# A recommendation tower on eight cores: the second layer's weight split is moved behind chunk 0's first layer

**Trace summary.** The page is one execution under the profiler, slowest core; times in us unless marked ns, Lnnn a source line. Parts: engine busy times, 40 slices in busy tenths (PEclk is TensorE's granted clock), DMA queues, the critical chain, the costliest instruction groups (busy, mean ns, idle before and its releaser), DMA issues.

```text
span 119.6 us, 1249 instructions; the slowest of 8 cores (117.1 to 119.6 us)
## 1 busy us (share of the span) xinstructions
PE 95.8 (80%) x311; PEld 56.8 (47%) x311; DVE 83.1 (69%) x85; ACT 60.7 (51%) x73; POOL 58.5 (49%) x40
## 2 busy tenths in 40 slices
PE   0000006989998999999999999999999999799891
PEld 0000003354463654555845666458676668567640
DVE  0603457027309979997698999998799999994402
ACT  0005441059159744295959980947985568530400
POOL 2487878777100000039509661299846739960000
PEclk9999999999999999999999999999999999999959
DMA  0999933820000000000000000000000000000000
GB/s 6 170 275 333 311 100 81 316 8 6 6 0 0 3 0 0 0 3 5 0 0 0 0 0 0 0 0 0 5 3 0 0 0 0 3 0 0 5 0 0
DMA packets 2217, 4.90 MB, mean 41 GB/s; under 512 B 801, under 2 KB 1186, under 8 KB 2082
## 3 DMA queue, kind: packets, MB, share of 16 engines
q1 hardware_dynamic: 1426, 4.65, 13.2%
q0 software_dynamic: 640, 0.17, 1.9%
q10 hardware_dynamic: 144, 0.00, 0.1%
HBM read 4.82 MB, written 0.00 MB: 40 GB/s over the span
## 4 chain that ended last, share of the span: by engine, by line
PE 57%; DVE 11%; issue 9%; ACT 7%; DMA 7%; POOLq 3%; POOL 2%; SPq 1%; DVEq 0%; ACTq 0%
PE banks L517 29%; DMA x<-in_split 7%; PE banks L531 5%; PE banks L527 5%; PE banks L528 5%; PE banks L561 5%; PE banks L509 4%; POOLq L112 3%; DVE raw L447 3%; DVE w_low L408 3%; PE banks L615 3%; ACT banks L317 2%; ACT high L314 2%; DVE whole L442 2%; POOL low L280 2%
## 5 line engine op out<-in xcount | busy, mean ns | idle before, releaser
L280 POOL TENSOR_TENSOR low<-raw,high 128x1024 fp32r<-128x1024 f32 x14 | 36.8, 2644 | 39.4 <-ACT high L314 39.4
L517 PE MATMUL banks<-whole,w_whole 128*128 128x512 f32 (+1 forms) x92 | 41.6, 593 | 0.5 <-DVE whole L442 0.5
L314 ACT ACTIVATE high<-raw 128x1024 fp32r<-128x1024 f32 x24 | 25.3, 1057 | 17.4 <-DVE raw L447 16.9
L442 DVE TENSOR_TENSOR whole<-x,banks 128x1024 f32<-128x1024 f32 (+2 forms) x20 | 23.2, 1188 | 12.7 <-ACT banks L317 6.8
L447 DVE TENSOR_TENSOR raw<-x,banks 128x1024 f32<-128x1024 f32 x24 | 28.3, 1210 | 0.7 <-ACT banks L317 0.7
L517 PEld LDWEIGHTS banks<-whole,w_whole 128*128 128x128 f32 (+1 forms) x92 | 17.2, 189 | 18.3 <-issue 17.3
L273 POOL DMA_INDIRECT emb<-in_tables,rows x20 | 21.0, 1052 | 7.7 <-issue 5.1
L527 PE MATMUL banks<-high,w_high 128*128 128x512 f32 x48 | 22.3, 465 | 0.0
L561 PE MATMUL banks<-w_whole,ident 120*128 120x512 f32 x6 | 5.5, 1083 | 18.9 <-DVE w_low L408 18.9
L528 PE MATMUL banks<-high,w_low 128*128 128x512 f32 x48 | 19.0, 395 | 0.0
L317 ACT ACTIVATE banks<-banks,small 32x512 f32<-32x512 f32 (+1 forms) x24 | 15.5, 647 | 4.9 <-PE banks L517 3.2
(11 more groups left out here) (46 smaller groups left out, 46.9 us busy)
## 6 DMA issues: line engine op xcount, KB each, us to landing
x<-in_split SPq DMA_DIRECT2D x1, 1024.0 KB
wt<-in_wt SPq DMA_DIRECT2D x2, 512.0 KB
w_whole<-in_whole SPq DMA_DIRECT2D x1, 768.0 KB
x<-in_split SPq DMA_DIRECT2D x1, 512.0 KB, 7.9
w_whole<-in_w SPq DMA_DIRECT2D x1, 420.0 KB, 5.6
w_rev<-in_w_rev SPq DMA_DIRECT2D x1, 420.0 KB, 7.3
emb<-in_tables,rows POOLq DMA_INDIRECT x20
w_whole<-in_whole SPq DMA_DIRECT2D x1, 256.0 KB
```

The lines of the kernel that those rows point to most:

```text
L280: pool.tensor_tensor(low[0:m, n % PART_SLOTS, 0:u], raw[0:m, n % RAW_SLOTS, 0:u], high[0:m, n % PART_SLOTS, 0:u], ALU.subtract).then_inc(l ...
L314: act.activation(high[0:m, n % PART_SLOTS, 0:u], raw[0:m, n % RAW_SLOTS, 0:u], ACT.Copy).then_inc(high_ready, 1)
L442: nc.vector.tensor_tensor(whole[0:m, k % WHOLE_SLOTS, 0:u], lhs, rhs, ALU.mult).then_inc(whole_ready, 1)
L517: ins = nc.tensor.matmul(z_sum, w_whole[0:m, WHOLE_AT[layer, t], :], whole[0:m, k % WHOLE_SLOTS, u], start=(start and u == 0), stop=(stop ...
```

**Timings so far.**

| what | value |
|---|---|
| time, median of 3 runs | 121.81 us (121.6 to 122.43) |
| the profiled execution | 121.24 us |
| its span on the slowest core (core 5) | 119.6 us |
| spans of cores 0 to 7 | 119.0, 117.2, 117.3, 119.5, 118.4, 119.6, 117.1, 119.4 us |
| mean granted clock of cores 0 to 7 | 0.986, 1.0, 1.0, 0.986, 1.0, 0.986, 1.0, 0.979 |
| TensorE matmul busy (PE) | 95.8 us, 80% |
| VectorE busy (DVE) | 83.1 us, 69% |
| ScalarE busy (ACT) | 60.7 us, 51% |
| GpSimd busy (POOL) | 58.5 us, 49% |
| PE busy, 37.0 to 82.7 us | 45.55 of 45.70 us |
| gathers (L273), mean of one | 1.05 us |
| layouts laid by ScalarE (L306), mean of one | 1.03 us |

**Reference program.**

```python
e = jnp.stack([tbl_0[ids[:, 0]], ..., tbl_38[ids[:, 38]]], axis=1)   # (512, 39, 16)
x0 = xk = e
for idx, (W, b) in enumerate(params):                 # W: (39, 39 or 64, 128)
    z = jnp.einsum('bhd,bkd,hks->bsd', x0, xk, W) + b[None, :, None]
    z = jax.nn.relu(z)
    if idx != n_layers - 1:
        half = z.shape[1] // 2
        xk = z[:, :half, :]
        direct.append(z[:, half:, :])
    else:
        direct.append(z)
logit = jnp.sum(jnp.concatenate(direct, axis=1), axis=-1)
...
h = jnp.concatenate([logit, dense_ctx], axis=1)
h = jnp.maximum(h @ W_top1 + b_top1, 0.0)
h = jnp.maximum(h @ W_top2 + b_top2, 0.0)
y = h @ W_top3
```

**Patch.** Layer 2's two weight loads are issued once chunk 0's gathers have landed. Layer 2's split is placed after chunk 0's five layouts on ScalarE, and after chunk 0's layer-0 products on VectorE. Warm-up and layer 1 wait for the first split only; layer 2 waits for the second. The warm-up has five matmuls instead of three. In the instruction records each of these is two passes.

```diff
-WARM_UP, FILL = 3, 11
+WARM_UP, FILL = 5, 11
...
-            for layer in (1, 2):
+            def weights(layer):
                 sp.dma_start(w_split[:, SPLIT_ENDS[layer - 1]:SPLIT_ENDS[layer], :], A[f"split{layer}"]).then_inc(split_in[layer], 16)
-            for layer in (1, 2):
-                if WHOLE_ENDS[layer] > WHOLE_ENDS[layer - 1]:
-                    sp.dma_start(w_whole[:, WHOLE_ENDS[layer - 1]:WHOLE_ENDS[layer], :], A[f"whole{layer}"]).then_inc(whole_in[layer], 16)
+                sp.dma_start(w_whole[:, WHOLE_ENDS[layer - 1]:WHOLE_ENDS[layer], :], A[f"whole{layer}"]).then_inc(whole_in[layer], 16)
+
+            weights(1)
             sp.wait_ge(gathered[0], 16 * GATHERS)
+            weights(2)
...
-            for layer in (1, 2):
-                split_weights(layer)
+            split_weights(1)
             act.wait_ge(small_in, 16)
             emb_high_part(0)
             for n in range(PAIRS):
                 lay(0, 1 + n)
+
+            split_weights(2)
...
-            for layer in (1, 2):
+
+            def split_weights(layer):
                 part = slice(SPLIT_ENDS[layer - 1], SPLIT_ENDS[layer])
                 dve.wait_ge(w_high_ready, layer)
                 nc.vector.tensor_tensor(w_low[:, part, :], w_split[:, part, :], w_high[:, part, :], ALU.subtract).then_inc(w_low_ready, 1)
...
+            split_weights(1)
             turn(0)
             for n, x in enumerate(ORDER):
+                if n == ENDS[0]:
+
+                    split_weights(2)
                 if n == TURN_AHEAD:
                     turn(1)
...
                     elif s == 2:
                         pe.wait_ge(whole_in[1], 16)
-                        pe.wait_ge(w_low_ready, 2)
+                        pe.wait_ge(w_low_ready, 1)
...
                     elif s == 4:
-                        if WHOLE_ENDS[2] > WHOLE_ENDS[1]:
-                            pe.wait_ge(whole_in[2], 16)
+                        pe.wait_ge(whole_in[2], 16)
+                        pe.wait_ge(w_low_ready, 2)
...
             pe.wait_ge(w0_ready, 1)
-
-            pe.wait_ge(w_low_ready, 2)
+            pe.wait_ge(w_low_ready, 1)
             for _ in range(WARM_UP):
                 keep_busy()
```

**Forecast.** Until the spread, core 5 was bound by a chain of gates, then by a nearly always busy TensorE. An earlier spread, capped by chunk 1's gathers at 1.7 to 2.7 us, was taken as 2.0 us: 119.8 us, range 118.6 to 121.8.

**After the run.** Slower: a run takes 2.4% more time than it did.

| what | before | after |
|---|---|---|
| time, median of 6 runs each | 121.91 us (121.15 to 122.43) | 124.89 us (123.95 to 132.81) |
| ratio to before | | 1.0236, 95% interval 1.0169 to 1.0302 |
| the profiled execution | 121.24 us | 123.95 us |
| its spans, cores 0 to 3 | 119.0, 117.2, 117.3, 119.5 us | 117.8, 116.2, 118.6, 117.0 us |
| its spans, cores 4 to 7 | 118.4, 119.6, 117.1, 119.4 us | 122.1, 122.3, 121.6, 122.1 us |

The change made the kernel slower by 2.4%, and the cores fall in two groups: layer 1 starts 1.2 to 2.6 us earlier on cores 0 to 3 and 1.1 to 2.4 us later on cores 4 to 7.

A forecast was written before the change was run, and what follows sets the result against it.

The forecast's parts named there:

- The gate: Kernel start, core 5: warm-up waits for the second weight split; starting behind the first begins the spread 2 to 3 us earlier.
- The extra warm-up passes: TensorE before chunk 0's spread: ten passes instead of six, done by about 21.3 us if the last four take 0.43 us.
- Chunk 1's gathers: Ahead of layer 1: they cap the gain at 1.7 us if unchanged, 2.7 us if they land 1 us earlier.
- The named way to no gain: Ahead of layer 1: moved 2.31 us split delays chunk 1's last gather to near 33.4 us; time 122.5 us.
- the forecast of the rest: Whole kernel, slowest core: the earlier start and moved split were taken to gain 2.0 us.

**Why the prediction was wrong.**

The main cause of the slower kernel is the rise from three to five warm-up matmuls. On cores 4 to 7 some of TensorE's semaphore signals are held up until about 33 us, in the kernel before too; the two added matmuls bring that hold forward into chunk 0's spread, the matmuls that make the shifted layouts, and ScalarE then lays the layouts late. With all the rest of the change the number of warm-up matmuls sets the time: none gave 120.70 us (one run), three 120.57, five, the change itself, 124.89, and nine 129.87. The three-matmul kernel was faster than the one before, which took 121.46 beside it (ratio 0.9877, interval 0.9818 to 0.9935); the whole change took 124.89 against 121.91 (ratio 1.0236). The two matmuls alone, added to the kernel before, gave 125.03 (ratio 1.0274, interval 1.0166 to 1.0381), unevenly: its four runs took 121.67 to 127.54.

Point by point:

- *The gate.* The prediction said that the warm-up waits for the second split and delays the spread, and that without this wait the spread would begin 2 to 3 us earlier. It did: at 20.77 instead of 23.32 us on core 5, and 1.2 to 3.0 us earlier on the eight cores.
- *The extra warm-up passes.* They were priced as their own time alone: four passes at 0.43 us, all ten done by about 21.3 us. Their time was no more than that (ten passes in 6.11 us on core 5, done at 19.70, ahead of the field vectors at 20.62). **This is the step that failed**: from the spread's earlier start the prediction went straight to an earlier start of layer 1's input (32.4 instead of 34.13 us), as if ScalarE had each signal when TensorE's matmul ends. The added passes' effect on those signals stood at nothing in the sum. On core 5 the last spread matmul ended at 24.58 and ScalarE could lay the last layout only at 32.91; layer 1's input came at 36.12.
- *What it cost.* On core 5 layer 1 starts 2.34 us later (39.40 against 37.06). TensorE stood idle for 4.52 us ahead of it, and the granted clock is 0.53 from 37 to 41 us and 0.74 from 41 to 47, where it was 1.00; layer 2's last matmul ends 4.35 us later (114.67 against 110.32), so 2.0 us more were lost. The last network gives some back: its second product takes 1.94 us instead of 3.46 (the clock had fallen to half there before, and did not now), and the span is 2.7 us longer.
- *Chunk 1's gathers.* They were forecast 1 us earlier without a split beside them. On core 5 the last one's issue ended at 28.86 instead of 30.46 us, 1.6 us earlier, and none took over 0.95 us from 12 us on. This part held, and its size was taken too small.
- *The named way to no gain*, the moved split of layer 2's weights holding up a gather, did not occur: on core 5 the second split begins at 35.83, long behind the last gather, and on core 2 the last gather's issue, from 29.04 us, took its usual 0.94 with the split beginning at 29.25. The time that this way gave, 122.5 us, was still short of the measured one, and it stood for another cause.
- *Without the two matmuls* the forecast of the rest was of the right kind and somewhat large: 0.9 us less by the medians and 1.5 by the ratio, where 2.0 had been taken. The hold costs there too: on core 5 layer 0's last matmul ended at 30.30, its signal arrived at 32.71, and ScalarE, idle for 2.24 us, started layer 1's input at 32.80.

The trace of before had a sign that was not looked for. On cores 4 to 7 layer 0's signals arrive in a bunch near 33 us (on core 5 at 33.40, 33.46 and 33.52, from matmuls that ended at 29.69, 31.46 and 33.18). The hold was there, and cost little, since ScalarE needs only the last of them, from 34.03.

What the runs show of the hold is this. TensorE's work ahead of the spread counts: with nine warm-up matmuls ScalarE on core 5 got the signal for its first layout only at 32.98, over 8 us late. The gathers have a part: with chunk 1's gathers held back until the spread was done, all six of the spread's signals came at once on every core with five warm-up matmuls. But a gather beside TensorE's work is not enough by itself, as those gathers then ran beside layer 0 and none of its recorded signals was late. It is not the late weight loads: putting them back to an early place left the gaps (126.92 us), and adding them, unread, to the kernel before changed nothing (ratio 0.9988, interval 0.9943 to 1.0032). Nor is the moved split needed: with five warm-up matmuls behind the first split as the only change to the kernel before, one core of the profiled run, the slowest of four, had the same gaps. That kernel's median was 122.01 us, though, about as before (121.89), so the same two matmuls cost less there, and what else in the change makes the hold so regular was not isolated.

What stays open is where in the chip the signals wait, and why only on cores 4 to 7. The same cores lose records of DMA arrivals in every trace: core 5 has 211 of them after and core 0 has 532. A path for such events that is full there would fit, but it is only a coincidence in place: cores 4 to 7 have 172 to 245 of these records after, and 159 to 217 in the faster kernel with three warm-up matmuls. No run isolates it. The warm-up matmuls send no signal in the kernel's code, so it is not signals of theirs that pile up. The Trainium skill (NOTIFIC — the notification-queue block, section 7.1, Overflow: three behaviours, one of which stalls the engine) says that the block which writes event records can push back on an engine when its queues fill. No run here shows that it did. Since every run here was recorded, the runs also can't tell whether the hold comes without recording.

**What to carry to other kernels.**

A warm-up is not priced by its own time alone: here two more matmuls, which ended before TensorE's next input was ready, turned a gain of 1.2% into a loss of 2.4% by making other signals late. Before an engine is given filler work, look in the trace at how long after its instructions its signals arrive, core by core, and beside which transfers. Where a change moves several things, run each alone: all but one constant of this change made a faster kernel, and the constant, from 3 to 5, hid it.

**What the hardware showed that was not expected.**

- TensorE's signals can arrive several us late: on core 7 after by 4.2, 8.2 and 8.1 us. On cores 4 to 7 they are held in steps, often of about 5.1 us (core 7 after: 22.05, 27.14, 32.24), and let go in a bunch between about 32 and 34 us in every kernel here but the one with the gathers held back. On cores 0 to 3 none was late. In the changed kernel those of ScalarE's and VectorE's own signals on core 7 that have a record arrive within 0.02 us of their instructions; eight have none, five of them between 22 and 31 us.
- A gather's issue that begins inside a VectorE subtraction of one SBUF tile from another ends 0.82 us after that subtraction: 14.90 behind 14.08 and 19.52 behind 18.70 on core 5 before. After, without the second split there, all issues from 12 us on take 0.94 or 0.95 us. The Trainium skill (SBUF — State Buffer, section Who interferes with whom) says that VectorE and GpSimd share a pair of ports under an exclusive lock. The trace agrees where VectorE began first. Where the gather began first, 0.06 us ahead of the first split after (12.15 against 12.21), neither was late: the gather took its usual 0.95 us and the split 1.23, as before.
